# The loop of a soft mixture of experts, written out step by step on four engines

## The chip, the cores and the metric

One core of a Trainium2 chip runs the whole kernel. The metric is the device time of one execution in microseconds (us). The core has five engines that run lists of their own and meet by semaphores: TensorE (PE, with its weight loads shown apart as PEld), VectorE (DVE), ScalarE (ACT), GpSimd (POOL) and SyncE (SP), which here issues the transfers.

## What is computed

The reference is a stack of eight layers on `x` of 32 x 128 x 128 (32 items of 128 tokens, width 128): four cross attentions to a context in turn with four feed-forward mixtures, each added to `x` with a gate. The change touches the second layer alone, the soft mixture:

```python
def _L0_ffn_ref(x, phi, W, b):          # D = 128, N = 64 experts, P = 32 slots each
    logits = jnp.einsum('bmd,dnp->bmnp', x, phi)
    dispatch = jax.nn.softmax(logits, axis=0)          # over the 32 items
    combine = jax.nn.softmax(logits.reshape(bsz, m, n * p), axis=-1).reshape(bsz, m, n, p)
    slots = jnp.einsum('bmd,bmnp->bnpd', x, dispatch)
    y = jnp.einsum('bnpd,nde->bnpe', slots, W) + b[None, :, None, :]
    return jnp.einsum('bnpd,bmnp->bmd', y, combine)
# in the stack:
x = x + jnp.tanh(g_ffn[0]) * _L0_ffn_ref(_layernorm(x, axis=-1), L0_ffn_phi, L0_ffn_W, L0_ffn_b)
```

All is in float32. The other layers are a cosine attention, a multi-head attention, a routed mixture of 32 experts, a perceiver attention, a mixture with top-2 routing, an attention of 16 heads and a block on selected tokens.

## The kernel before

Every layer is a block in which each engine has its own list of instructions; layers are set apart by a barrier of all engines. The soft mixture is `layer1_soft_moe`. The 2048 columns (64 experts x 32 slots) are cut into 16 chunks of 4 experts (128 columns), the 32 items into 8 groups of 4. A *unit* is one chunk with one group: 16 x 8 = 128 units, each a tile of 128 x 512.

A unit passes through a pipeline of stages with fixed lags, counted in steps. In step t an engine does, in a fixed order, its part of every stage whose unit t - lag exists. So in one step PE makes the logits of unit t, ACT and DVE treat units that began earlier, and the last stage adds the result of unit t - 26. The whole takes 128 + 26 = 154 steps. What the steps hold on each engine, with the lines:

- PE: logits (L2463), the transposes of the combine weights (L2452), slots (L2425), the experts (L2413, for two units in every even step) and the way back to the tokens (L2436).
- ACT: copies out of the banks (L2355 logits, L2347 transposed weights, L2363 slots), the exponentials of the combine weights (L2375, four per unit) and of the dispatch weights (L2382).
- DVE: L2298 shifts the logits of a unit by the maximum (lag 11), L2304 scales them (lag 21), L2312 keeps the running maximum over the items (lag 1, not for the first group of a chunk), L2282 adds the bias to the experts' output, L2268 adds to the accumulator, L2323 takes the rows' maxima. Once per chunk come `new_maxima` (L2229, L2233, L2238) and `new_sums` (L2244, L2251, L2253, L2256).
- POOL: waits for L2304 (L2182) and for L2312 (L2185), then adds up the exponentials (L2194, lag 12, not for the first group of a chunk; waits L2189, L2191) and rescales the accumulator (L2202, lag 25).
- SP: loads the experts' weights chunk by chunk, 16 pairs of transfers, each written out.

`steps` (L2138) emits the list for PE, ACT, DVE and POOL alike. Steps 0 to 31 are written out with constants. Steps 32 to 127 are a hardware loop on each of the four engines: `LOOP` = 24 steps (three chunks, so that all rings of buffers come round) times `ROUNDS` = (128 - 32) // 24 = 4 rounds. Steps 128 to 153 are written out again. `unit(i, m)` (L2132) gives the numbers of a unit: with i = None they are constants; inside the loop they are expressions in the loop's register i, so the value of a wait such as `pool.wait_ge(exps, n + 1)` and the place of a chunk in `phi` are computed by the engine's sequencer when the round runs. Which buffer a unit uses is a constant in either case.

Of the kernel before, what the change touches and what calls it, by code (L numbers as in the profile page):

```python
# [2072 lines left out]
def layer1_soft_moe(core, held, w, bias):  # L2073
# [17 lines left out]
    STEPS, LOOP_FROM, LOOP = UNITS + ADD, 32, RING  # L2091
    ROUNDS = (UNITS - LOOP_FROM) // LOOP
    with ExitStack() as ctx:
# [38 lines left out]
        def unit(i, m):  # L2132

            if i is None:
                return m, m // GROUPS, m % GROUPS, m
            return i * LOOP + m, i * 3 + m // GROUPS, m % GROUPS, m

        def steps(eng, step):  # L2138

            def at(i, t):  # L2140
                def due(lag):
                    return unit(i, t - lag) if i is not None or 0 <= t - lag < UNITS else None

                def chunk_due(lag):
                    ends = (t - lag) % GROUPS == 0 and (i is not None or 0 <= t - lag < UNITS)
                    return unit(i, t - lag)[1:4:2] if ends else None
                step(due, chunk_due, t, i)
            for t in range(LOOP_FROM):
                at(None, t)
            with eng.Fori(0, ROUNDS) as i:  # L2150
                for k in range(LOOP):
                    at(i, LOOP_FROM + k)
            for t in range(LOOP_FROM + ROUNDS * LOOP, STEPS):
                at(None, t)

        with nc.Block() as block:
# [10 lines left out]
            def _(pool):  # L2167
# [11 lines left out]
                def step(due, chunk_due, t, i):  # L2179
# [17 lines left out]
                    if at:  # L2197
                        n, c, g, m = at
                        pool.wait_ge(factors, c + 1)
                        if m >= GROUPS:  # L2200
                            pool.wait_ge(added, n - GROUPS + 1)
                        nc.gpsimd.tensor_tensor(acc[:, group(g), :], acc[:, group(g), :],  # L2202
                                                factor[:, m // GROUPS % 3, group(g)].unsqueeze(2).to_broadcast([S, G, D]),
                                                ALU.mult).then_inc(rescaled, 1)
                steps(pool, step)

            @block.vector
            def _(dve):
# [76 lines left out]
                def step(due, chunk_due, t, i):  # L2285
# [43 lines left out]
                    if t >= UNITS - GROUPS + ADD:  # L2329
                        finish(t - ADD - UNITS + GROUPS)  # L2330
                steps(dve, step)

            @block.scalar
            def _(act):
# [5 lines left out]
                def step(due, chunk_due, t, i):  # L2340
# [43 lines left out]
                    if ended:  # L2384
                        c, m = ended
                        act.wait_ge(diffs, c + 1)
                        nc.scalar.activation(factor[:, m // GROUPS % 3, :], factor[:, m // GROUPS % 3, :],
                                             ACT.Exp).then_inc(factors, 1)
                steps(act, step)

            @block.tensor
# [170 lines left out]
```

## Time and profile before

| | us |
|---|---|
| median of 3 runs | 2226.41 |
| lowest and highest run | 2219.57, 2226.76 |
| the profiled execution | 2225.49 |
| its span, first to last instruction | 2223.7 |
| mean granted clock of TensorE over the span | 0.933 of full speed |
| the soft mixture's first logits, last accumulation | 126.9, 718.5 |
| its steps 32 to 127 (the loop) | about 217 to 637 |

The profile shows one execution. Busy time is the time in which an engine ran instructions; waits, branches and the arithmetic of the sequencers are not in it. A row of the timeline gives start, duration, engine, line, operation, tiles and, in square brackets, the idle time of the engine before it and what ended it; "issue" is idle time for which the profile shows no releaser. A small q behind an engine's name marks an instruction of its sequencer. Steps and units have no names in the profile; they are counted off on lines that run once per step.

### The profile page before, as it was taken

To read this page: it belongs to the slowest core of one execution; us is meant where nothing else is said; L and a number is where in the kernel's file an instruction comes from. 1 tells how busy PE (TensorE), PEld (TensorE's weight loads), DVE (VectorE), ACT (ScalarE), POOL (GpSimd) and SP (SyncE) were. 2 spreads that over 40 slices of the span, in tenths; PEclk is the share of its full clock that TensorE was granted. 3 is DMA by queue.
4 is the path that set the end of the run, shared out by engine and by line. 5 is a ranking of instruction groups with operands and counts; after the bars stand their busy time and mean duration, and the time that the engine had idled before them with its cause. 6 is when DMAs were issued, how large, how long until landed. Compare 5 with 4: busy or idle time off the path is not lost. (4 is left out here: it accounts for less than half of the span.)

```text
span 2223.7 us, 47787 instructions
## 1 busy us (share of the span) xinstructions
PE 1990.5 (90%) x18071; PEld 1505.1 (68%) x18071; DVE 1573.9 (71%) x3176; ACT 1244.3 (56%) x2822; POOL 794.1 (36%) x692
## 2 busy tenths in 40 slices
PE   6668999999998799969999996897998799999986
PEld 3358999899987466646666664675585566666666
DVE  5789999999998888844444535765476666666665
ACT  3269888888882567742332323784522466666641
POOL 1034454444554233305444544432000233333333
PEclk7579999999999899989999998998999899999995
DMA  2100000000000200016335430001000000000001
GB/s 61 44 1 8 9 15 8 14 14 9 14 8 3 81 9 9 2 31 141 77 84 124 101 78 18 11 1 54 1 1 8 5 5 5 5 5 5 1 1 40
DMA packets 41407, 61.71 MB, mean 28 GB/s; under 512 B 9464, under 2 KB 18208, under 8 KB 40800
## 3 DMA queue, kind: packets, MB, share of 16 engines
q1 hardware_dynamic: 41184, 58.66, 10.8%
q8 instruction: 150, 2.46, 0.5%
q14 instruction: 73, 0.60, 0.1%
HBM read 56.02 MB, written 2.62 MB: 26 GB/s over the span
## 5 line engine op out<-in xcount | busy, mean ns | idle before, releaser
L842 POOL TENSOR_TENSOR a_probs<-a_probs,a_rsums 128x1024 f32<-128x1024 f32 x64 | 121.3, 1896 | 317.7 <-DVE a_rsums L892 317.7
L1545 POOL TENSOR_TENSOR f_h<-f_gated,f_w_spread 128x512 f32<-128x512 f32 x128 | 161.4, 1266 | 196.0 <-DVE f_gated L1599 89.3
L1599 DVE TENSOR_TENSOR f_gated<-f_silu,f_up 128x512 f32<-128x512 f32 x128 | 87.0, 685 | 183.9 <-PE f_up L1676 172.6
L1639 ACT ACTIVATE f_silu<-f_gate 128x512 f32<-128x512 f32 x128 | 76.4, 597 | 232.8 <-PE f_gate L1676 231.9
L2375 ACT ACTIVATE f_combine<-f_logits,f_neg_row_max 128x128 f32<-128x128 f32 x512 | 198.5, 395 | 0.5 <-DVE f_neg_row_max L2233 0.5
L2194 POOL TENSOR_TENSOR f_slot_sum<-f_slot_sum,f_logits 128x512 f32<-128x512 f32 x96 | 122.7, 1279 | 180.0 <-DVE f_slot_max L2312 94.7
L1691 PEld LDWEIGHTS f_acc<-f_down,f_h 128*128 128x128 f32 x1024 | 129.8, 193 | 42.9 <-issue 38.0
L2202 POOL TENSOR_TENSOR f_acc<-f_acc,f_row_factor 128x512 f32<-128x512 f32 x128 | 136.8, 1070 | 60.7 <-DVE f_slot_max L2312 38.5
L2436 PE MATMUL f_give_bank<-f_y,f_combineT 128*128 128x128 f32 x1024 | 141.0, 281 | 12.8 <-DVE f_y L2282 7.5
L880 DVE TENSOR_REDUCE a_negmax<-a_score_bank 128x8 f32<-128x1024 f32 x64 | 78.3, 1223 | 101.6 <-PE a_score_bank L1026 101.6
L2425 PE MATMUL f_slot_bank<-f_logits,f_xn 128*128 128x128 f32 x1024 | 136.8, 277 | 6.5 <-issue 5.5
L2463 PE MATMUL f_logit_bank<-f_phi,f_xT 128*128 (+1 forms) x1024 | 137.6, 281 | 3.8 <-ACT f_logits L2355 3.8
L2436 PEld LDWEIGHTS f_give_bank<-f_y,f_combineT 128*128 128x128 f32 x1024 | 126.0, 194 | 20.3 <-DVE f_y L2282 15.0
L1691 PE MATMUL f_acc<-f_down,f_h 128*128 128x128 f32 x1024 | 132.7, 277 | 2.8 <-POOL f_h L1545 2.8
L1676 PE MATMUL f_gate<-f_xT,f_gate_up 128*128 128x512 f32 x256 | 134.0, 606 | 1.0 <-DVE f_gated L1599 0.2
L2298 DVE TENSOR_TENSOR f_logits<-f_logits,f_neg_slot_max 128x512 f32<-128x512 f32 x128 | 132.5, 1035 | 3.0 <-ACT f_combine L2375 3.0
L1676 PE MATMUL f_up<-f_xT,f_gate_up 128*128 128x512 f32 x256 | 131.6, 596 | 0.0
L2463 PEld LDWEIGHTS f_logit_bank<-f_phi,f_xT 128*128 128x128 f32 x1024 | 127.6, 197 | 4.4 <-ACT f_logits L2355 4.3
L2425 PEld LDWEIGHTS f_slot_bank<-f_logits,f_xn 128*128 128x128 f32 x1024 | 124.7, 192 | 8.4 <-issue 6.9
L2413 PE MATMUL f_expert_bank<-f_w,f_slots 128*32 128x128 f32 x4096 | 126.1, 276 | 0.0
L2413 PEld LDWEIGHTS f_expert_bank<-f_w,f_slots 128*32 128x32 f32 x4096 | 108.8, 111 | 8.0 <-issue 0.4
L953 ACT ACTIVATE a_probs<-a_probs 128x1024 f32<-128x1024 f32 x64 | 67.8, 1060 | 71.8 <-DVE a_probs L883 71.8
(331 smaller groups left out, 4968.4 us busy)
## 6 DMA issues: line engine op xcount, KB each, us to landing
f_w_spread<-f_routing_rows SPq DMA_DIRECT2D x64, 512.0 KB, 9.4
f_w<-in_f_w SPq DMA_DIRECT2D x16, 256.0 KB, 2.5
a_cT<-in_ctxT SPq DMA_DIRECT2D x16, 192.0 KB, 2.5
f_gate_up<-in_f_guT SPq DMA_DIRECT2D x1, 2048.0 KB, 7.3
out<-x_resident SPq DMA_DIRECT2D x8, 256.0 KB, 2.4
c_cT<-in_ctxT SPq DMA_DIRECT2D x8, 192.0 KB, 2.8
a_ctx<-in_ctx SPq DMA_DIRECT2D x8, 192.0 KB, 2.6
f_phi<-in_f_phi SPq DMA_DIRECT2D x1, 1024.0 KB, 6.3
```

What stands on the lines that cost most here:

```text
L842: nc.gpsimd.tensor_tensor(probs[:, u], probs[:, u], rsums[:, u, :].unsqueeze(2).to_broadcast([S, 8, S]), ALU.mult).then_inc(normalised, 1)
L1545: nc.gpsimd.tensor_tensor(h[:, u % KEPT, :], gated[:, u % 2, :], w_spread[:, u // PER, u % PER, :], ALU.mult).then_inc(weighted, 1)
L1676: nc.tensor.matmul(ps[step % 2][:, :], gu_w[:, step, k, :], norm.xT[:, s, :], start=True, stop=True).then_inc(done, 1)
L1691: last = nc.tensor.matmul(acc[s][:, j * D:(j + 1) * D], h[:, u % KEPT, j * S:(j + 1) * S], down_w[:, u, :], start=u == 0 and j == 0, stop= ...
L2194: nc.gpsimd.tensor_tensor(slot_sum[:, :, :], slot_sum[:, :, :] if g > 1 else raw[:, (m - 1) % RING], raw[:, m % RING], ALU.add).then_inc(p ...
L2202: nc.gpsimd.tensor_tensor(acc[:, group(g), :], acc[:, group(g), :], factor[:, m // GROUPS % 3, group(g)].unsqueeze(2).to_broadcast([S, G, D]),
L2298: nc.vector.tensor_tensor(e, e, wide(neg_slot[:, m // GROUPS % 3, :]), ALU.add).then_inc(shifts, 1)
L2375: last = nc.scalar.activation(back[:, m % BACKS, j, :], raw[:, m % RING, j, :], ACT.Exp, bias=neg_row[:, k, b:b + 1], accum_out=row_part[: ...
L2413: last = nc.tensor.matmul(expert_banks[m % 2][rows, j * D:(j + 1) * D], slots[:, m % KEPT, j, rows], w_s[:, k, e, :], start=True, stop=True)
L2425: last = nc.tensor.matmul(slot_bank[:, j * CH:(j + 1) * CH], xn[:, g * G + j, :], raw[:, m % RING, j, :], start=True, stop=True)
L2436: last = nc.tensor.matmul(give_banks[m % 2][:, j * D:(j + 1) * D], backT[:, m % TURNED, j, :], y[:, m % KEPT, j, :], start=True, stop=True)
L2463: last = nc.tensor.matmul(logit_banks[m % 2][:, j * CH:(j + 1) * CH], xT[:, g * G + j, :], phi_c[:, c, :], start=True, stop=True)
```

## The change

The loop of 4 rounds of 24 steps is written out, on PE, ACT, DVE and POOL: all 154 steps are now emitted with i = None, in the same order, with the same lags, buffers and waits. No arithmetic operation, transfer or wait is added, removed or moved. The values of the waits and the places in `phi` become constants, and the three more rounds are in the program as code. The whole diff:

```diff
                     return unit(i, t - lag)[1:4:2] if ends else None
                 step(due, chunk_due, t, i)
-            for t in range(LOOP_FROM):
-                at(None, t)
-            with eng.Fori(0, ROUNDS) as i:
-                for k in range(LOOP):
-                    at(i, LOOP_FROM + k)
-            for t in range(LOOP_FROM + ROUNDS * LOOP, STEPS):
+            for t in range(STEPS):
                 at(None, t)
```

## Rows read from the trace of the kernel before

**Rows 1.** The page, part 1: busy us, share of the span, instructions.

```profile
PE 1990.5 (90%) x18071; PEld 1505.1 (68%) x18071; DVE 1573.9 (71%) x3176; ACT 1244.3 (56%) x2822; POOL 794.1 (36%) x692
```

**Rows 2.** Windows: busy us of each engine, granted clock, DMA share and GB/s.

```profile
core 0: us, PE busy (x) PEld busy (x) DVE busy (x) ACT busy (x) POOL busy (x), PEclk, DMA share, GB/s
252.50:287.40 34.90, 34.12 (x484) 32.23 (x482) 34.87 (x55) 29.76 (x97) 17.13 (x16) 1.00 0.04 12
...
425.00:428.00 3.00, 3.00 (x26) 2.74 (x29) 2.42 (x5) 2.10 (x10) 1.52 (x2) 0.55 0.04 10
```

**Rows 3.** Timeline, DVE's L2268 in steps 40, 48, 56, 64, 80, 88, 104, 112.

```profile
252.07 0.68 DVE L2268 TENSOR_TENSOR f_acc<-f_give_bank,f_acc 128x512 f32<-128x512 f32 x1
...
286.82 0.68 DVE L2268 TENSOR_TENSOR f_acc<-f_give_bank,f_acc 128x512 f32<-128x512 f32 x1
...
321.53 0.68 DVE L2268 TENSOR_TENSOR f_acc<-f_give_bank,f_acc 128x512 f32<-128x512 f32 x1
...
356.66 0.68 DVE L2268 TENSOR_TENSOR f_acc<-f_give_bank,f_acc 128x512 f32<-128x512 f32 x1
...
426.15 0.68 DVE L2268 TENSOR_TENSOR f_acc<-f_give_bank,f_acc 128x512 f32<-128x512 f32 x1
...
463.11 0.68 DVE L2268 TENSOR_TENSOR f_acc<-f_give_bank,f_acc 128x512 f32<-128x512 f32 x1
...
532.58 0.68 DVE L2268 TENSOR_TENSOR f_acc<-f_give_bank,f_acc 128x512 f32<-128x512 f32 x1
...
567.76 0.68 DVE L2268 TENSOR_TENSOR f_acc<-f_give_bank,f_acc 128x512 f32<-128x512 f32 x1
```

**Rows 4.** L2298: one chunk from 252, steps 30 to 32, and 217 to 637 us.

```profile
L2298 DVE TENSOR_TENSOR f_logits<-f_logits,f_neg_slot_max x8: 678/1328/1348, 255.2 to 284.4; 128x512 f32<-128x512 f32 x8
...
L2298 DVE TENSOR_TENSOR f_logits<-f_logits,f_neg_slot_max x3: 1234/1245/1248, 206.6 to 214.9; 128x512 f32<-128x512 f32 x3
...
L2298 DVE TENSOR_TENSOR f_logits<-f_logits,f_neg_slot_max 128x512 f32<-128x512 f32 x96 | 103.6, 1079 | 0.9 <-ACT f_combine L2375 0.9
```

(The first two: duration in ns, least/median/most, and first and last start.)

**Rows 5.** Timeline of PE: the start of the logits (L2463) of steps 56 and 64.

```profile
323.98 0.28 PE L2463 MATMUL f_logit_bank<-f_phi,f_xT 128*128 x1
...
357.25 0.28 PE L2463 MATMUL f_logit_bank<-f_phi,f_xT 128*128 x1
```

**Rows 6.** Timeline, the hand-over from DVE to POOL in step 38, in the loop.

```profile
242.94 0.68 DVE L2312 TENSOR_TENSOR f_slot_max<-f_slot_max,f_logits 128x512 f32<-128x512 f32 x1
...
243.86 1.28 POOL L2194 TENSOR_TENSOR f_slot_sum<-f_slot_sum,f_logits 128x512 f32<-128x512 f32 x1 [1.99 <-ACT f_logits L2382]
```

**Rows 7.** Timeline, the same hand-over in step 30, before the loop.

```profile
208.37 0.68 DVE L2312 TENSOR_TENSOR f_slot_max<-f_slot_max,f_logits 128x512 f32<-128x512 f32 x1
...
209.18 1.27 POOL L2194 TENSOR_TENSOR f_slot_sum<-f_slot_sum,f_logits 128x512 f32<-128x512 f32 x1 [1.89 <-DVE f_slot_max L2312]
```

**Rows 8.** Sequencer instructions of L2189 and L2150: ns least/median/most, first, last start.

```profile
L2189 POOLq ALU_OP  x84: 32/32/45, 217.4 to 633.1; - x84
...
L2150 PEldq COMPARE_BRANCH  x4: 76/3549/3769, 315.8 to 631.5; - x4
L2150 DVEq COMPARE_BRANCH  x4: 50/62/72, 315.9 to 631.6; - x4
...
L2150 ACTq COMPARE_BRANCH  x4: 40/45/45, 316.3 to 632.0; - x4
```

**Rows 9.** Timeline, PE's first matmul behind the second taken back edge.

```profile
424.50 0.37 PE L2425 MATMUL f_slot_bank<-f_logits,f_xn 128*128 128x128 f32 x1 [1.99 <-issue]
```

**Rows 10.** Waits, 217 to 637 us: us in total, times, longest.

```profile
PE f_slot_bank L2425 <- issue: 5.5, 3, 2.0
```

**Rows 11.** The page, part 3: a queue, packets, MB, share of 16 engines.

```profile
q8 instruction: 150, 2.46, 0.5%
```

## The prediction

> **What bounds the kernel now.** I read four views of the profile. The busy shares first: TensorE (PE) leads over the whole span, 1990.5 of 2223.7 us, and VectorE (DVE) has 1573.9 [rows 1]. Over a kernel of eight layers this does not say what a stage waits for, so I went to the soft mixture alone. There the work goes in steps; steps 32 to 127 are the loop that the change writes out, between about 217 and 637 us. The windows of eight steps (one chunk) give the bound: DVE is busy 34.87 of 34.90 us, PE 34.12, ScalarE (ACT) 29.76, GpSimd (POOL) 17.13 [rows 2]. DVE never rests, and it issues nothing for most of that time except 512-wide operations, each started about 0.60 us after the one before.
>
> Then the timeline, to see what DVE's time is made of. L2268 runs once per step. From its start in step 40 to that in step 48 is 286.82 - 252.07 = 34.75 us, and from step 64 to 80 it is 426.15 - 356.66 = 69.49, or 34.75 per chunk: the undisturbed period [rows 3]. L2298, the shift of the logits, takes 0.68 us in three steps of a chunk and about 1.33 us in the other five (its median over the eight is 1.328) [rows 4]. The long ones begin while POOL's L2202 runs and end after it. Over the 96 steps the line costs 103.6 us; 60 at 1.33 and 36 at 0.68 would be 104.3 [rows 4]. So in five steps of eight DVE's time depends on when POOL finishes its pair L2194 and L2202, and POOL starts that pair when DVE's L2312 is over. That is a closed circle of the two engines: L2312, hand-over, L2194, L2202, end of L2298, L2304, L2312.
>
> PE is not in the circle, but near. After a disturbance it runs without gaps until it has caught up: its logits of step 56 start at 323.98 and of step 64 at 357.25, 33.27 us for a chunk [rows 5]. That is its floor, 1.48 us per chunk under the present period.
>
> **The register arithmetic.** In the loop every wait's value and some addresses depend on the round, so each engine's sequencer computes them. On DVE, ACT and PE this runs ahead while the engine works and DVE is busy all the time, so I cost its removal at nothing there; the cover is the running operation, and it is gone only where a sequencer has been held by a wait. POOL is just that case: it waits for DVE in every step. In step 38 (loop) L2312 ends at 242.94 + 0.68 = 243.62 and POOL's L2194 starts at 243.86, 0.24 us later [rows 6]. In step 30, which the same function emits with constants, L2312 ends at 208.37 + 0.68 = 209.05 and L2194 starts at 209.18, 0.13 us later [rows 7]. The sequencer's arithmetic at L2189 (84 times, 32 ns each) and at the waits after it stands exactly there [rows 8]. The price lands on DVE: L2298 takes 1.234 to 1.248 us in the three blocked steps 30 to 32, whose hand-over lies before the loop, and 1.328 at the median of a chunk inside [rows 4]. Both ways the difference is 0.09 to 0.10 us; I take 0.09. Blocked steps in the loop: 96 x 5/8 = 60. Sum: 60 x 0.09 = 5.4 us. Ends: 0.08 us in 57 steps (three blocked steps follow a back edge and were short anyhow) is 4.6; 0.11 in 60 is 6.6. The other three steps of a chunk are DVE's own chain and gain nothing.
>
> After that the period is 34.75 - 0.45 = 34.30 us, still 1.03 above PE's floor of 33.27, so PE does not become the bound.
>
> The Trainium skill's page "Advanced Engine Details and Errata", section Sequencer Loop, says that other engine instructions are read and queued while the sequencer executes a control instruction. By it the arithmetic would be free everywhere and this term zero. DVE's row agrees, POOL's hand-over does not; that case is rival A.
>
> **The back edges.** Four rounds of 24 steps have three taken back edges, before steps 56, 80 and 104. PE's compare-and-branch takes 3549 ns at the median of four (the least, 76 ns, is that of the untaken exit), against 62 ns on DVE [rows 8]. On ACT the branch itself is 45 ns. PE then starts its next matmul up to 1.99 us late; in 217 to 637 us such idle time of PE is 5.5 us in three pieces [rows 9, 10]. PE's slack takes back most of it. What is left is read from DVE's periods across each edge: step 48 to 56 is 34.71 and 56 to 64 is 356.66 - 321.53 = 35.13, an excess of 0.38 over 34.75; 80 to 88 is 463.11 - 426.15 = 36.96, an excess of 2.21; 104 to 112 is 567.76 - 532.58 = 35.18, an excess of 0.43 [rows 3]. Together 3.0 us. The middle one is dearer because the granted clock then fell from 2.4 to 1.2 GHz: 0.55 on the mean of 425 to 428 us, right behind PE's idle 1.99 us [rows 2, 9]. Without idling at an edge there is no such fall; were the fall to come anyhow, this term would be 3 x 0.4 = 1.2 us. With three falls, as an execution may have, it would be 3 x 2.21 = 6.6. I take 3.0, what the profiled execution shows.
>
> The same page, section Control Flow Timing, gives about 108 ns for a compare-and-branch. By it three edges cost 0.3 us and the sum would be 5.7. PE's row of 3549 ns contradicts it. "Runtime: NRT & Kernel Launch" of the Trainium skill, section Instruction fetch mechanics, says that a taken branch to code outside the fetched window waits for a fetch; the trace agrees for PE, and not for DVE.
>
> **What is added.** Three more copies of 24 steps of code on PE, DVE, ACT and POOL; no wait, transfer or arithmetic operation changes, and SyncE's list (already written out) stays. How long straight-line code of this length takes to bring in has no row of its own. Nearest are the 24 steps within a round, which are straight-line already, and in them PE shows no long idle time but the three pieces at the edges [rows 10]: zero. The other end is rival B. Below nothing I see no reason. The layers behind begin after a barrier and hold only short loops on SyncE, so the gain reaches the end; they meet the clock at another moment, which may give or take.
>
> **Sum.** 5.4 + 3.0 = 8.4 us. The profiled execution took 2225.5 us (span 2223.7 and 1.8 around it): 2225.5 - 8.4 = 2217.1. It lies 0.9 under the median of the three runs, 2226.4, and 5.9 over the lowest, 2219.6.
>
> **Rivals.** *A: the arithmetic costs nothing*, or the time it gives back at the hand-over is lost to another wait of POOL (for ACT's exponentials, L2194's other releaser). Then only the edges count: 2225.5 - 3.0 = 2222.5. For it speaks that on DVE it is hidden; against it, that two independent rows (hand-over and length of L2298) agree on 0.09 us and that steps 30 and 38 differ in nothing else. Chance 0.12.
>
> *B: slower, by fetching.* PE's written-out code stalls again and again as it did at the edges. The instruction queue moved 150 packets over 2223.7 us, one in 14.8 us, or 2.3 in a chunk [rows 11]. With 1.8 us for each PE would need 33.27 + 4.2 = 37.5 us for a chunk, 2.7 more than now; over 12 chunks 32.6 us, less the 3.0 of the edges: 2255. The point from which it decides: PE's stalls in a chunk pass 34.75 + 0.25 - 33.27 = 1.73 us, one per chunk. Against it: within rounds there is none now. Chance 0.05. The section on instruction fetch named above says that crossing into the next block in straight-line code is mostly hidden, which the same rows bear out.
>
> *C: more is gained.* DVE and POOL fall into another order in which fewer L2298 are blocked, and PE's floor becomes the period: (34.75 - 33.27) x 12 + 3.0 = 20.8 us, 2204.7. Nothing in the written-out steps 26 to 31 shows it: the blocked ones stay blocked. Chance 0.05.
>
> *D: the layers behind give or take.* The fall of the clock in the loop cost 2.21 - 0.4 = 1.8 us. Two such falls fewer or more later make 3.6 us: 2213.5 or 2220.7. Chance 0.15, half to each side. The forecast has 0.63.
>
> **The numbers that follow.** Predicted: 2217.1. The range reaches down over D to the forecast less the 5.9 us between the profiled and the lowest run, 2211, and a little on: 2210.5; up over A and the 0.9 between profiled run and median: 2224. Outside are B, C and some ill luck. A measurement of this kernel tells about 0.3%, 6.7 us, from no change. The forecast's 8.4 is over that by only 1.7, about what the two terms may miss by and less than the runs scatter: of its 0.63 I count 0.48 as faster and 0.15 as the same. D gives 0.07 and 0.08, C 0.05 faster, A 0.12 the same, B 0.05 slower. That is 0.60, 0.35 and 0.05.
>
> **What would show it.** In the profile after: no branch at L2150; hand-over from L2312 to L2194 of 0.13 us throughout; L2298's long form at 1.24 us, still five in eight; the period of L2268 34.3 us; no idle time of PE for "issue" of over 1 us in this layer and the clock at full until about 700 us. The step on the arithmetic is wrong if the hand-over shrinks and the period does not. The step on the edges is wrong if a like stall comes back elsewhere in the layer. The prediction fails as a whole if the layer ends 8 us earlier and the kernel does not.

## The result, and the profile after

The changed kernel takes 2218.19 us at the median of 20 runs (2213.11 to 2223.93), the kernel before 2225.59 us (20 runs, 2219.57 to 2231.70). The ratio is 0.9967, 95% interval 0.9958 to 0.9977: 7.3 us faster, 5.1 to 9.3. Two kernels of the experiments whose soft mixture runs as the changed one's does (one round, and the first dose) gave 0.9963 and 0.9959.

The page of the changed kernel, span and part 1 (busy us, share of the span, instructions), to be read beside rows 1:

```profile
span 2211.3 us, 47014 instructions
PE 1982.8 (90%) x18071; PEld 1500.0 (68%) x18071; DVE 1570.9 (71%) x3176; ACT 1243.9 (56%) x2822; POOL 792.9 (36%) x692
```

The engines ran the same 18071, 3176, 2822 and 692 instructions; the 773 fewer in the span are arithmetic, waits and branches of the sequencers. The span of this one execution is 12.4 us shorter, which overstates the change: it is the fastest of the 20 runs. What the change did is read inside the layer. Timeline of DVE, the accumulation (L2263, was L2268) in steps 40, 80, 88 and 128, to be read beside rows 3:

```profile
250.38 0.68 DVE L2263 TENSOR_TENSOR f_acc<-f_give_bank,f_acc 128x512 f32<-128x512 f32 x1
...
422.06 0.68 DVE L2263 TENSOR_TENSOR f_acc<-f_give_bank,f_acc 128x512 f32<-128x512 f32 x1
...
456.38 0.68 DVE L2263 TENSOR_TENSOR f_acc<-f_give_bank,f_acc 128x512 f32<-128x512 f32 x1
...
627.98 0.68 DVE L2263 TENSOR_TENSOR f_acc<-f_give_bank,f_acc 128x512 f32<-128x512 f32 x1
```

Steps 40 to 80 are five chunks in 171.68 us, 34.34 each. Steps 80 to 88, once the dear edge with 36.96 us, take 34.32. The least and the most of the twelve chunks from step 32 to 128 are 34.31 and 34.35. The whole stretch takes 411.92 us (216.06 to 627.98) where it took 419.95 (217.29 to 637.24).

The hand-over from DVE's maximum to POOL, step 38, beside rows 6 and 7:

```profile
241.46 0.68 DVE L2307 TENSOR_TENSOR f_slot_max<-f_slot_max,f_logits 128x512 f32<-128x512 f32 x1
...
242.27 1.28 POOL L2189 TENSOR_TENSOR f_slot_sum<-f_slot_sum,f_logits 128x512 f32<-128x512 f32 x1 [1.88 <-DVE f_slot_max L2307]
```

It is 242.27 - 242.14 = 0.13 us, as it was in step 30 before; of the steps of the old loop one alone, 75, has more (0.42). Between the end of DVE's maximum and the start of POOL's sum the trace has two instructions of POOL's sequencer in each step now, where it had three: the arithmetic of the line that was L2189 is gone [rows 8]. The shift L2298 is L2293 now; its group over the 96 steps, and the windows of one chunk, beside rows 4 and 2:

```profile
L2293 DVE TENSOR_TENSOR f_logits<-f_logits,f_neg_slot_max 128x512 f32<-128x512 f32 x96 | 98.8, 1030 | 0.0
```

```profile
core 0: us, PE busy (x) PEld busy (x) DVE busy (x) ACT busy (x) POOL busy (x), PEclk, DMA share, GB/s
250.37:284.69 34.32, 33.57 (x489) 31.95 (x483) 34.22 (x55) 29.76 (x99) 16.98 (x15) 1.00 0.05 12
```

L2293 costs 98.8 us, 4.8 less; 59 of its 94 instances in steps 34 to 127 are still held up by POOL. DVE's idle time in the chunk is 0.10 us now (34.22 busy of 34.32), where it was 0.03. The 0.07 more stand at one place, ahead of the small operation that writes `f_row_factor` once per chunk (L2233, was L2238). The groups over the loop, before and after, and that wait in the changed kernel:

```profile
L2238 DVE TENSOR_TENSOR f_row_factor<-f_neg_row_max 128x32 f32<-128x32 f32 x12 | 2.3, 192 | 0.4
...
L2233 DVE TENSOR_TENSOR f_row_factor<-f_neg_row_max 128x32 f32<-128x32 f32 x12 | 2.3, 193 | 1.2
...
L2232 DVEq EVENT_SEMAPHORE  x12: 21/21/21, 219.0 to 596.6; - x12
```

DVE's idle time before that operation went from 0.4 to 1.2 us in twelve chunks, 0.07 each. In the trace of before no instruction of the sequencer stands between it and the operation ahead of it, whose result it waits for; in that of the changed kernel the wait at L2232 does. Between 180 and 640 us PE has no idle time over 0.5 us for "issue", and the granted clock stays at the full 2.4 GHz.

### The profile page after: what moved, and what is told of

Same layout as the page of the kernel before. It is cut to its first block and busy times, and to the rows that moved or that the text cites. A ratio compares the mean times of both kernels' runs of the same rounds, so it can differ in the third digit from the quotient of the medians.

```text
span 2211.3 us, 47014 instructions
## 1 busy us (share of the span) xinstructions
PE 1982.8 (90%) x18071; PEld 1500.0 (68%) x18071; DVE 1570.9 (71%) x3176; ACT 1243.9 (56%) x2822; POOL 792.9 (36%) x692
## 5 line engine op out<-in xcount | busy, mean ns | idle before, releaser
L2189 POOL TENSOR_TENSOR f_slot_sum<-f_slot_sum,f_logits 128x512 f32<-128x512 f32 x96 | 122.7, 1278 | 172.1 <-DVE f_slot_max L2307 138.1
L2458 PE MATMUL f_logit_bank<-f_phi,f_xT 128*128 128x128 f32 x1024 | 137.4, 280 | 3.8 <-ACT f_logits L2350 3.8
L2293 DVE TENSOR_TENSOR f_logits<-f_logits,f_neg_slot_max 128x512 f32<-128x512 f32 x128 | 127.9, 999 | 2.1 <-ACT f_combine L2370 2.1
```

Source lines behind the costliest of these rows:

```text
L2189: nc.gpsimd.tensor_tensor(slot_sum[:, :, :], slot_sum[:, :, :] if g > 1 else raw[:, (m - 1) % RING], raw[:, m % RING], ALU.add).then_inc(p ...
L2293: nc.vector.tensor_tensor(e, e, wide(neg_slot[:, m // GROUPS % 3, :]), ALU.add).then_inc(shifts, 1)
L2458: last = nc.tensor.matmul(logit_banks[m % 2][:, j * CH:(j + 1) * CH], xT[:, g * G + j, :], phi_c[:, c, :], start=True, stop=True)
```

## The experiments

An engine is called rolled where it keeps the loop. Theory: the period falls because POOL's own sequencer work behind its wait for DVE is gone; the excess at the back edges is PE's. Rivals: another engine's arithmetic, ACT's back edge, the length of the code. In the kernels that write out some lists and keep the loop on others, the only edit is which engines take which path:

```diff
+            if name in WRITTEN_OUT:          # a tuple of engines, different in each kernel
+                for t in range(STEPS):
+                    at(None, t)
+                return
             for t in range(LOOP_FROM):
                 at(None, t)
             with eng.Fori(0, ROUNDS) as i:
```

All periods and excesses below are differences of starts of the accumulation, as in rows 3; the excess of an edge is its chunk less the undisturbed period of the same profile.

### POOL's list alone written out

`WRITTEN_OUT = ("pool",)`, measured twice.

> GpSimd's list written out, the loop kept on TensorE, VectorE and ScalarE. Theory (the register arithmetic that counts is GpSimd's own, behind its wait for VectorE; the back edges are TensorE's): the hand-over from VectorE's maximum to GpSimd's sum falls to 0.13 us, the period of a chunk from 34.75 to 34.3 us, and the three back edges stay, each at 0.4 us or, with a fall of the clock, 2.2: 5.4 us faster than before, 0.9976 of its time. Rival 1 (VectorE's or ScalarE's arithmetic sets the pace): the period stays 34.75 us, no change. Rival 2 (once the circle is shorter, the edges cost more, since TensorE has less slack, 1.05 instead of 1.48 us per chunk, to take them back): excess of 0.8 to 1 us per edge, 4 us faster.

Measured the first time: 2223.7 us, ratio 1.0005 (0.9993 to 1.0017): no gain. Yet the trace shows the theory's period. The hand-over in step 72, and the chunk behind the first edge with the next one (steps 56, 64, 72):

```profile
390.72 0.68 DVE L2318 TENSOR_TENSOR f_slot_max<-f_slot_max,f_logits 128x512 f32<-128x512 f32 x1
...
391.54 1.28 POOL L2200 TENSOR_TENSOR f_slot_sum<-f_slot_sum,f_logits 128x512 f32<-128x512 f32 x1 [1.89 <-DVE f_slot_max L2318]
```

```profile
321.86 0.68 DVE L2274 TENSOR_TENSOR f_acc<-f_give_bank,f_acc 128x512 f32<-128x512 f32 x1
...
357.09 0.68 DVE L2274 TENSOR_TENSOR f_acc<-f_give_bank,f_acc 128x512 f32<-128x512 f32 x1
...
391.32 0.68 DVE L2274 TENSOR_TENSOR f_acc<-f_give_bank,f_acc 128x512 f32<-128x512 f32 x1
```

Hand-over 0.14 us, period 34.23 to 34.28 us; rival 1 is out. Behind the edge the chunk takes 35.23 us, an excess of 0.99, the other two 0.65 and 0.71: rival 2. That explains 1.2 us of what is missing. The second measurement asked for the rest.

> The kernel with GpSimd's list alone written out once more, for a second profile. In its first profile the loop was 6.6 us shorter than before, in its twelve runs the time was the same. Theory (falls of the clock behind TensorE's back edges take the gain back in some executions): in this profile the period is 34.25 us again, and where the granted clock falls behind an edge the chunk has an excess of 2.4 to 2.7 us, where not 0.6 to 1.0; the runs lie between 2218 and 2232 us with a median of 2222 to 2225. Rival (the loss lies outside this layer, by how the code of GpSimd is placed): no falls in the layer, and a stretch after it that is longer than in the changed kernel by 5 us.

Measured: 2222.1 us, ratio 0.9981 (0.9970 to 0.9993). The same program, and two intervals that hardly touch: four microseconds are about what such a comparison can be off by. In this profile the granted clock fell behind the first edge, and the excesses are 2.67 (with the fall), 0.83 and 0.91. The loops of the two profiles, 413.4 and 415.4 us, are 6.6 and 4.5 shorter than before, and behind the layer both executions take 1.6 to 2.4 us more than the changed kernel's, not the rival's 5. What the first set of runs lost beyond the edges no trace shows: it stays open. PE behind that edge, and the window with its clock:

```profile
318.12 0.37 PE L2431 MATMUL f_slot_bank<-f_logits,f_xn 128*128 128x128 f32 x1 [1.98 <-issue]
```

```profile
318.00:322.00 4.00, 3.88 (x32) 3.62 (x36) 2.80 (x5) 2.84 (x11) 2.26 (x2) 0.61 0.13 40
```

### PE's list alone written out

> TensorE's list alone written out. Theory: the hand-over stays 0.22 to 0.24 us and the period 34.75 us, but the excess of the chunks behind the back edges and TensorE's idle pieces of 1.7 to 2.0 us go: 1.2 us faster without a fall of the clock in the run compared, 3.0 with one, 0.9986 to 0.9995 of the time before. Rival 1 (ScalarE's back edge, behind which it resumes 2.7 us later, costs as much): an excess of 0.4 us per edge stays. Rival 2 (the arithmetic on TensorE matters): the period falls under 34.7 us.

Measured: 2220.4 us, ratio 0.9980 (0.9970 to 0.9989), 4.4 us faster, 2.4 to 6.7. The period is 34.71 to 34.79 us in every chunk, those behind the places of the old edges included, and the hand-over 0.22 to 0.24. ACT still takes its back edge (idle 0.75 us behind the first), and no excess comes of it. So the edges' cost is PE's alone. The 4.4 us don't contradict the 3.0 us of the one profiled execution: the interval holds both, and the loop of this kernel's profile, 417.1 us, is 2.9 shorter than before.

### DVE's and ACT's lists written out

> VectorE's and ScalarE's lists written out, the loop kept on TensorE and GpSimd. Theory (their arithmetic runs behind work, their back edges too): period 34.75 us, hand-over 0.22 to 0.24 us, excess at the edges 0.4 us or 2.2 with a fall of the clock; no change, within 0.5 us. Rival (VectorE's own arithmetic is part of the circle): period 34.3 to 34.5 us and 3 to 5 us faster.

Measured: 2224.7 us, ratio 1.0001 (0.9988 to 1.0014); period 34.79 to 34.88, hand-over 0.22 to 0.24 us. The arithmetic of DVE and ACT costs nothing; the rival is out. The period is even 0.08 us longer than before, and it is so again in the kernel that follows below with POOL alone rolled. It is the place shown for the changed kernel: in the loop of every profile with rolled DVE the idle time ahead of `f_row_factor` is 0.03 us per chunk; in every one with DVE's waits as constants it is 0.10 (0.13 with the split further below). Here:

```profile
L2244 DVE TENSOR_TENSOR f_row_factor<-f_neg_row_max 128x32 f32<-128x32 f32 x12 | 2.3, 192 | 1.3
```

So writing out DVE's list lengthens the circle a little. The excesses are 0.05, 0.49 and, with a fall of the clock, 1.90.

### All but PE's written out

> GpSimd's, VectorE's and ScalarE's lists written out, TensorE's alone kept in the loop. Theory (period from GpSimd's hand-over, edges from TensorE): in the trace the period is 34.3 us and the hand-over 0.13, and the three chunks behind the edges are longer by 0.6 to 1.0 us each, as with GpSimd's list alone written out (0.99, 0.65, 0.71), or by 2.5 to 3.5 where the clock falls. As a time: 2219 us if the clock falls no oftener than before; 2223 to 2225 us, no better than before, if with GpSimd's list written out the edges really take the 5.4 us back, as that kernel's runs say (2223.7 us). Rival (the missing gain of that kernel has to do with VectorE or ScalarE still rolled): 2218 us.

Measured: 2221.9 us, ratio 0.9993 (0.9977 to 1.0010). The profiled execution shows the loss at its worst: period 34.32 us as in the changed kernel, and a fall of the clock behind each of the three edges. PE and the window behind the first, and the accumulation in steps 48, 56 and 64:

```profile
319.24 0.37 PE L2431 MATMUL f_slot_bank<-f_logits,f_xn 128*128 128x128 f32 x1 [2.12 <-issue]
```

```profile
319.00:323.00 4.00, 3.76 (x24) 3.52 (x28) 2.79 (x5) 1.93 (x8) 2.27 (x2) 0.57 0.12 36
```

```profile
286.20 0.68 DVE L2274 TENSOR_TENSOR f_acc<-f_give_bank,f_acc 128x512 f32<-128x512 f32 x1
...
320.52 0.68 DVE L2274 TENSOR_TENSOR f_acc<-f_give_bank,f_acc 128x512 f32<-128x512 f32 x1
...
357.47 0.68 DVE L2274 TENSOR_TENSOR f_acc<-f_give_bank,f_acc 128x512 f32<-128x512 f32 x1
```

The chunk takes 36.95 us instead of 34.32. The three excesses are 2.63, 2.64 and 2.45, together 7.7 us, against 5.1 us won by the shorter period: the loop takes 419.6 us, as before. The rival (2218 us by an unknown partner) is out as to the mechanism; the median lies between the two forecasts.

### POOL alone in the loop

> TensorE's, VectorE's and ScalarE's lists written out, GpSimd's alone kept in the loop: the complement of the kernel with GpSimd's list alone written out. Theory (the 0.43 us per chunk are GpSimd's own sequencer work behind its wait): hand-over 0.22 to 0.24 us, period 34.75 us, no excess at the edges since TensorE takes none: loop of 417.0 us, 5.1 us slower than the changed kernel and 3 to 4.4 us faster than before, 2220 to 2222 us. Rival (the arithmetic of another engine takes part in the hand-over): hand-over under 0.2 us, period 34.3 to 34.6 us.

Measured: 2220.4 us, ratio 0.9976 (0.9963 to 0.9988). The hand-over in step 72:

```profile
390.18 0.68 DVE L2318 TENSOR_TENSOR f_slot_max<-f_slot_max,f_logits 128x512 f32<-128x512 f32 x1
...
391.08 1.28 POOL L2200 TENSOR_TENSOR f_slot_sum<-f_slot_sum,f_logits 128x512 f32<-128x512 f32 x1 [1.97 <-ACT f_logits L2388]
```

0.22 us; the period is 34.80 to 34.88, no edge shows, the loop takes 418.0 us. Undone on POOL alone, the gain per chunk is gone wholly. Together with its counterpart this settles whose arithmetic it was. The periods make a table of two terms: 34.75 us with POOL, DVE and ACT rolled, 34.25 with POOL's list written out, 34.83 with DVE's and ACT's, 34.33 with all three (PE's list makes no difference to the first, third and fourth, which were each measured with it rolled and written out). POOL's is worth 0.50 us per chunk in both columns, five times 0.10; DVE's and ACT's cost 0.08 in both.

### Fewer rounds

Two rounds of 48 steps, and one round of 96, the loop on all engines:

```diff
-    STEPS, LOOP_FROM, LOOP = UNITS + ADD, 32, RING
+    STEPS, LOOP_FROM, LOOP = UNITS + ADD, 32, 2 * RING       # 4 * RING in the other
-            return i * LOOP + m, i * 3 + m // GROUPS, m % GROUPS, m
+            return i * LOOP + m, i * 6 + m // GROUPS, m % GROUPS, m       # i * 12
...
-                                expand(n, g, m, m // RING if i is None else i + m // RING)
+                                expand(n, g, m, m // RING if i is None else i * 2 + m // RING)       # two rounds only
```

> The loop kept on all engines with two rounds of 48 steps: register values as before, one taken back edge instead of three. Theory: period 34.75 us, hand-over 0.22 to 0.24, TensorE idle for 1.7 to 2.0 us at one edge only; with 4.3 us for three edges (what writing out TensorE alone gave) two thirds of it go: 2.9 us faster than before, 2221.8 us. Rival (the register arithmetic is not a cost; one round of 96 was as fast as written out for its missing edges): half to all of 7 us gone, period 34.3 us.

Measured: 2221.8 us, ratio 0.9980 (0.9964 to 0.9997). The period is 34.70 to 34.78 in eleven chunks; only 80 to 88 is longer, 37.00, with PE idle for 2.03 us and a fall of the clock. One edge, one excess.

> The loop kept on all four engines, but as one round of 96 steps: all waits still have register values, and no back edge is taken. Theory: the period stays 34.75 us and the hand-over 0.22 to 0.24 us; the three edges go: loop of 12 x 34.75 = 417.0 us against 419.95 before, 3.0 us faster than the profiled execution of before, 1.2 us faster than an execution without a fall of the clock. Rival (a register value costs nothing in itself and the code size or the edges were all of it): loop of 412 us, 8 us faster.

Measured: 2217.1 us, ratio 0.9963 (0.9950 to 0.9976); period 34.30 to 34.35, hand-over 0.13, loop 411.96 us. Taken by itself this is the rival's number, but the edit didn't do what I had written. POOL's L2189 in its trace, beside rows 8:

```profile
L2189 POOLq EVENT_SEMAPHORE  x83: 17/17/2344, 148.3 to 625.5; - x83
```

There is no arithmetic in that line any more. With one round the register has one value only, and the waits came out as constants. So this kernel is the written-out one in another form, with a loop's branch that is never taken, and tells nothing of arithmetic without edges. POOL alone in the loop tells that.

### The dose

> All written out, as in the changed kernel, and three more waits on GpSimd, already fulfilled, behind its wait for VectorE's maximum, in each of the 154 steps. Theory (the hand-over stands in the circle in five steps of eight): each wait adds 0.06 to 0.1 us, the hand-over goes from 0.13 to 0.3 to 0.43 us, and the period rises by five times that difference, from 34.32 to 35.2 to 35.8 us; over some 15 chunks 13 to 22 us slower than the changed kernel, 2231 to 2240 us. Rival (GpSimd's lateness is taken up by slack and the 0.45 us per chunk had another source): period under 34.5 us.

```diff
                         pool.wait_ge(slot_seen, at[1] * (GROUPS - 1) + at[2])
+                    for _ in range(3):
+                        pool.wait_ge(cleared, 2)
```

Measured: 2215.8 us, ratio 0.9959 (0.9941 to 0.9976), hand-over 0.13, period 34.31 to 34.33. The theory's forecast failed, and for want of a dose: between L2312's end and POOL's sum the trace has no instruction more than in the changed kernel; the equal waits had been joined with others. Increments that nobody reads came out apart:

```diff
                         pool.wait_ge(slot_seen, at[1] * (GROUPS - 1) + at[2])
+                        for _ in range(2):
+                            pool.sem_inc(marked, 1)
```

> All written out, and GpSimd's sequencer counts up a semaphore that nobody reads, twice, behind its wait for VectorE's maximum (the three equal waits of the earlier kernel had been joined with others, and no instruction had come into the path). Theory: each increment is one more sequencer instruction in the hand-over, 0.06 to 0.1 us, which goes from 0.13 to 0.25 to 0.35 us; the period rises by five (with the step whose sum waits for the scaling alone left out, four) times the difference, from 34.32 to 34.8 to 35.4 us; 8 to 16 us slower than the changed kernel over the whole layer. Rival (the hand-over isn't in the circle): period 34.3 us.

Measured: 2226.7 us, ratio 1.0004 (0.9989 to 1.0019); all of the change's gain is spent. The hand-over in step 72:

```profile
391.09 0.68 DVE L2311 TENSOR_TENSOR f_slot_max<-f_slot_max,f_logits 128x512 f32<-128x512 f32 x1
...
392.09 1.27 POOL L2193 TENSOR_TENSOR f_slot_sum<-f_slot_sum,f_logits 128x512 f32<-128x512 f32 x1 [2.06 <-DVE f_slot_max L2311]
```

It is 0.32 us by these rows, 0.31 at the median of all steps: 0.18 more for two more instructions of the sequencer in the hand-over, four where the changed kernel has two (the second increment, and a wait at L2190, come between). The register arithmetic was one more, for 0.09 to 0.10. The period went from 34.32 to 35.03 (35.01 to 35.05 in ten of twelve chunks, 35.17 and 35.19 in the other two), 0.71 us, four times the 0.18: the edit stands in the four blocked hand-overs that wait for the maximum, not in the fifth, where the sum waits for the scaling. The loop takes 420.7 us, 8.8 more.

### POOL's operations made shorter

If the period is made of the circle (POOL's two operations, the end of DVE's L2298, its L2304 and L2312, and the hand-over), the biggest term is POOL's. One item of four of each rescaling goes to ACT, all lists written out:

```diff
+                        most = slice(g * G, g * G + G - 1)
-                        nc.gpsimd.tensor_tensor(acc[:, group(g), :], acc[:, group(g), :],
-                                                factor[:, m // GROUPS % 3, group(g)].unsqueeze(2).to_broadcast([S, G, D]),
+                        nc.gpsimd.tensor_tensor(acc[:, most, :], acc[:, most, :],
+                                                factor[:, m // GROUPS % 3, most].unsqueeze(2).to_broadcast([S, G - 1, D]),
...
+                    at = due(RESCALE)                       # at the end of ScalarE's step
+                    if at:
+                        n, c, g, m = at
+                        act.wait_ge(factors, c + 1)
+                        act.wait_ge(cleared, 2)
+                        if m >= GROUPS:
+                            act.wait_ge(added, n - GROUPS + 1)
+                        b = g * G + G - 1
+                        nc.scalar.activation(acc[:, b, :], acc[:, b, :], ACT.Copy,
+                                             scale=factor[:, m // GROUPS % 3, b:b + 1]).then_inc(rest_rescaled, 1)
```

VectorE waits for `rest_rescaled` where it waited for `rescaled`.

> All written out, and of each rescaling of the accumulator one item of four goes from GpSimd to ScalarE (four times smaller than the whole: 128 x 128), so that GpSimd's L2202 treats 384 columns. Theory (period = VectorE's three operations that share the port with GpSimd, plus hand-over, plus GpSimd's two operations): L2202 falls from 1.04 to some 0.8 us, five blocked steps of eight get 0.25 us shorter, 1.2 us per chunk, down to TensorE's floor of 33.27 us: period 33.3 to 33.5 us, over 15 chunks 12 to 15 us faster than the changed kernel, 2204 to 2206 us. Rival 1 (ScalarE, busy 29.8 of 34.8 us and now with 8 x 0.38 more, delays its exponentials and with them GpSimd): period 34.0 to 34.8 us. Rival 2 (GpSimd's time isn't proportional to the columns): L2202 stays over 0.95 us, period 34.0 us.

Measured: 2198.25 us (6 runs, 2194.91 to 2199.84), ratio 0.9874 (0.9854 to 0.9895): faster than both kernels. A window of a chunk, and the two groups of the rescaling in 216 to 616 us:

```profile
315.00:348.30 33.30, 33.30 (x492) 31.89 (x484) 33.17 (x55) 31.47 (x106) 15.29 (x15) 1.00 0.05 12
```

```profile
L2199 POOL TENSOR_TENSOR f_acc<-f_acc,f_row_factor 128x384 f32<-128x384 f32 x96 | 79.5, 828 | 42.2 <-DVE f_logits L2303 42.2
```

```profile
L2396 ACT ACTIVATE f_acc<-f_acc,f_row_factor 128x128 f32<-128x128 f32 x96 | 37.8, 393 | 0.0
```

L2202's part on POOL fell from 1.04 to 0.83 us. Five steps times 0.21 would be 1.05 us per chunk, to 33.27; the period is 33.27 to 33.32, and PE is now busy 33.30 of 33.30 us, at the floor read before [rows 5]. POOL's circle and PE's floor meet here, so this kernel alone can't tell which of them sets the 33.28; the next one can. ACT, at 31.47, holds nobody up. The loop takes 399.4 us, 12.6 less than in the changed kernel, and the rest of the layer 4.1 less; the medians differ by some 20, three more than the layer shows, which is within what such comparisons are off by.

The same split with the loop kept on all engines asks what the write-out is worth once PE has no slack:

> The split of the rescaling as in the kernel before last but two (one item of four on ScalarE), but with the loop of four rounds of 24 steps kept on all four engines as before. Theory: the circle of VectorE and GpSimd alone would need 34.75 - 5 x 0.23 = 33.6 us per chunk, 0.3 above TensorE's floor of 33.27, so the register arithmetic now costs 0.3 us per chunk instead of 0.43, and each edge costs more, since TensorE has next to no slack left to take it back: 1.4 to 2.0 us without a fall of the clock, 3.2 to 3.8 with one. Loop of 12 x 33.6 + 4.2 to 11.4 = 407 to 415 us, against 399.4 written out with the split, 2206 to 2214 us. Rival 1 (edges cost what they did before the split): 2202 to 2205 us. Rival 2 (the arithmetic hides wholly behind TensorE once that is the bound): period 33.3 us.

Measured: 2210.1 us, ratio 0.9923 (0.9901 to 0.9945). The windows of the chunk before the first edge and of the one behind it:

```profile
285.60:319.24 33.64, 31.31 (x433) 29.78 (x425) 33.61 (x55) 30.32 (x100) 15.27 (x15) 1.00 0.05 13
319.24:354.63 35.39, 35.39 (x538) 33.99 (x540) 33.67 (x55) 32.93 (x111) 15.28 (x15) 1.00 0.04 12
```

The period is 33.64 to 33.72, the theory's 33.6: 1.07 us less than before (34.75 to 33.68), five times 0.21, and here PE's floor, 0.4 lower, doesn't hide it. The excesses are 1.7, 1.4 and 1.3 us without any fall of the clock, for idle pieces of PE of 2.02, 1.75 and 1.65 us. Loop 408.6 us. With the split, writing out is worth 9.3 us in the loop and 11.8 at the medians (10.9 by the ratios), against 8.0 and 7.4 (7.3 by the ratio) without. The 8.0 hold a fall of the clock, the 9.3 none.

### The edges together

Excess of the chunk behind a taken back edge of PE, in us, by the undisturbed period of its kernel:

| period | clock stays at 2.4 GHz | clock falls to 1.2 GHz |
|---|---|---|
| 34.74 to 34.83 (before, DVE and ACT out, two rounds) | 0.38, 0.43, 0.05, 0.49 | 2.21, 1.90, 2.26 |
| 34.25 to 34.32 (POOL out twice, all but PE out) | 0.99, 0.65, 0.71, 0.83, 0.91 | 2.67, 2.63, 2.64, 2.45 |
| 33.68 (split, all rolled) | 1.7, 1.4, 1.3 | none seen |

Every edge left PE idle for 1.55 to 2.14 us. Half a microsecond less of period makes an edge about 0.5 us dearer, since PE, floor 33.27, has that much less to take it back with. The sum comes out edge by edge: the idle time less PE's slack of one chunk (period less 33.27) lies 0.00 to 0.12 us under each of the twelve excesses without a fall. In the kernel before, the first edge gives 1.74 - 1.48 = 0.26 for 0.38; with DVE and ACT written out, 1.55 - 1.56 is nothing for 0.05, and 2.05 - 1.56 = 0.49 for 0.49; with the split, 2.02 - 0.41 = 1.61 for 1.71. With a fall the excess is 1.55 to 1.70 us more than idle time less slack. In the upper two rows the clock fell behind seven of sixteen edges. The idle time ahead of the falls was 1.86 to 2.14 us and of the others 1.55 to 2.05, so the idle time alone doesn't decide it here.

## Why the prediction was right, step by step

**What bounds the stage.** The closed circle of DVE and POOL was right. Both dose experiments put their price where the circle says (0.18 us more in four steps gave 0.71; 0.21 less in five, with the loop kept, gave 1.07), and PE's floor of 33.27 us showed itself at 33.28 when the circle was shortened and the lists were written out.

**The register arithmetic.** Forecast 0.09 us in 60 steps, 5.4 us, and a period of 34.30. Measured 34.33 on the mean of twelve, (34.75 - 34.33) x 12 = 5.1 us. The agreement is in part luck. POOL's term was a little small: its own rows give 0.11 us by the hand-over and 0.08 by the length of L2298 (the text said 0.09 to 0.10), and what came was 0.10 in 60 steps, 6.0 us. And DVE's term, put at nothing, is a cost: written out, its list has the wait at L2232 ahead of `f_row_factor`; with it the period is 0.08 us longer, 0.9 us in twelve chunks. The arithmetic itself costs nothing on DVE, ACT and PE, as forecast: no kernel that writes out their lists without POOL's has a period under 34.71. The Trainium skill's "Advanced Engine Details and Errata", section Sequencer Loop, says that other engine instructions can be read and queued while the sequencer executes a control instruction. The runs agree with that on those three; on POOL, whose sequencer stands at a wait in each step, the hand-over is 0.10 us longer with the arithmetic than without.

**The back edges.** Forecast 3.0 us, what the profiled execution showed and what is left of the loop's 8.0 us beside the period's 5.1; PE's list alone gave 4.4 (2.4 to 6.7). The size was taken from one execution with one fall of the clock in three edges. Over the profiles the falls are seven in sixteen, (7 x 2.1 + 9 x 0.4) / 16 = 1.1 us per edge at the old period, 3.4 us for three, an estimate from all kernels together: the term may be slightly small, within what the range allowed for. That the price of an edge is a remainder of PE's slack was said; that it therefore isn't a constant, I left out, and the forecast that followed for POOL's list alone (5.4 us) failed by it. The two terms are not independent: the second half of the gain is only safe once PE's edges are gone.

**The sum.** Forecast 8.4 us; the loop became 419.95 - 411.92 = 8.0 us shorter. Forecast 2217.1 us, measured 2218.2, and 7.3 us (5.1 to 9.3) by the ratio. The gain lies so near the 0.3% (it is 0.33%) as the text said.

**The rivals.** A (arithmetic free) is refuted by the period, and by POOL alone in the loop. B (stalls in straight-line code) didn't come: no idle time of PE over 0.5 us for "issue" in 180 to 640 us. C (fewer blocked steps) no: 59 of the 94 instances take over 0.8 us in both kernels. D can't be told from the scatter: behind this layer the kernel does the same work, and the profiled executions differ by 2.8 us there.

**What would show it.** The signs named came: no branch line, hand-over 0.13 in all steps but one, the long form at 1.24 (mean of the blocked ones 1.236), period 34.3, clock at full until 700 us.

## What to carry to other kernels

Sequencer work (a register's arithmetic, an increment, a wait) cost nothing here behind a running operation, and 0.07 to 0.10 us an instruction behind a wait: look for the hand-over that closes the circle of the bounding engines, and count the instructions between its wait and the first operation, before and after, on each engine of the circle. Writing out took one away on POOL, in five places of a chunk, and put one in on DVE, in one. A stall of an engine with slack costs only what the slack can't take back, so each gain elsewhere makes the stall dearer: cost such edits together, and remove the stall first. And read the floor of the next engine from where it catches up after a disturbance: 33.27 us, and no chunk of the split kernel was shorter.

## What the runs showed of the hardware

PE's taken back edge took 3.5 to 3.8 us on its sequencer in the kernel before, whose body has 24 steps [rows 8], and left PE idle for 1.55 to 2.14 us in all nineteen cases of all kernels (2.03 with a body of 48). With PE's list alone written out the branches of DVE, ACT and POOL stayed, with far shorter bodies, and cost nothing that shows in the period. Why PE's takes so long no run here tells. In seven of the nineteen the granted clock then fell to 1.2 GHz, which added 1.55 to 1.70 us to the chunk beyond what the idle time left of itself. Behind a wait that has just ended, two more instructions of GpSimd's sequencer took 0.18 us, one more 0.09 to 0.10, and one more of VectorE's 0.07. GpSimd's multiplication of two f32 tiles fell from 1.04 to 0.83 us with 384 columns instead of 512, less than in proportion. A loop of one round came out with constant waits, and equal waits in a row as one: an edit meant as a dose is to be looked up in the trace before its time is believed.
